# A fused attention and mixture-of-experts layer on one core: the last round's order table is replaced, and the closing stage is worked off inside it by chunks

## Chip, cores and metric

The kernel runs on one core of a Trainium2 chip. The metric is the device time of one execution in microseconds (us); the median of several is taken. Its engines are TensorE (PE), VectorE (DVE), ScalarE (ACT), GpSimd (POOL) and SyncE (SP), which only issues DMAs here.

## What is computed

T = 4096 tokens of D = 256 features, 16 heads of 16, 8 experts of 1024 hidden units, 2 experts per token, float32.

```python
x  = query                                     # (1, 4096, 256)
xn = layernorm(x)
# causal attention on xn
q, k, v = split(xn @ in_proj.T)                # 16 heads of 16
a = softmax(q @ k.T / 4 + causal_mask) @ v
attn = a @ out_proj.T
# mixture of experts on xn, capacity C = 1280 per expert
gates, idx = top_k(softmax(xn @ wg), 2); gates /= sum(gates)
buf[pos] = xn                                  # pos: slot of token and choice
y = silu(buf @ fc1.T + b1) @ fc2 + b2          # per expert
res = xn + gates[0] * y[pos[0]] + gates[1] * y[pos[1]]
ffn = (res - mean) * rsqrt(var + 1e-5) * gamma + beta
return x + attn + ffn
```

## The kernel before, in words

A **front** (8 chunks of 512 tokens) norms x, stores xn to DRAM (`xn_d`), makes q, k, v and the logits of the experts, and finds each token's slot (`pos`).

Then come 8 **rounds**. Round r does attention heads 2r and 2r+1 and expert r. Each round is a list of steps, written out by hand as a string: `FIRST_ORDER` for round 0, `ORDER` for 1 to 6, `LAST_ORDER` for 7. Every engine walks the same list and does its own share of each step, in that order; digits behind a letter are PSUM banks. The steps:

- M (head, tile, block): scores on PE (L932), then a DVE reduction for the row maximum (L1223). N, R: the maxima of a chunk are put together, turned and sent by SyncE into rows of the operand `q_op` (L503). Four chunks of M of each round are done in the round before, so the last round has 208 M, not 288.
- S (chunk, head, block): scores again, turned (L954), exp on ACT (L783). V: four S tiles times v, eight matmuls (L984). O: at the end of a chunk of 512 tokens ACT copies the sums (L789), PE turns them (L845), DVE divides (L1248 to L1252) and SyncE stores them to `ao_d`.
- F: the steps of the expert in slabs of 256 slots: X (turn a gathered slab), H (first layer), Y (second layer). G: its activation on ACT (L800, L804) and POOL (L686, L688). POOL gathers the next slab by indirect DMA (L660); DVE adds the bias at the last Y of a slab (L1264, L1267), SyncE stores it to `y_d`. Each round has 5 slabs.

Then comes the **back**, over 8 chunks. POOL gathers two rows of `y_d` for each token (`pool_gather`, L706, 64 indirect DMAs into `rows_g`, which lies over `v_all`, `q_op0` and `k_op0`). DVE's T (`group_residual`, L1202 to L1207) makes the residual and its statistics, U (`group_norm`, L1212) subtracts the mean and multiplies by gamma. POOL makes the reciprocal deviation (`pool_rstd`, L712, L714) and adds beta to x (`add_beta`, L718). PE (`pe_back`) turns the attention output read from `ao_d` (L845), adds x + beta through a matmul with the unit matrix (L1070) and multiplies by wo (L1077); ACT copies between them (`act_back`, L831). DVE (`dve_back`, L1290) multiplies by the deviation and adds, SyncE stores. The first eight T and U stand in the last round's list, behind its last R, the second but last O and the last Y; the others follow in the list `LATE`. On DVE five T come ahead of chunk 7's O so.

Of the kernel before, what the change touches and what calls it, by code (L numbers as in the profile page):

```python
# [10 lines left out]
ALU = mybir.AluOpType  # L11
# [32 lines left out]
EARLY = 8  # L44
# [11 lines left out]
LEAD = 4  # L56

# [40 lines left out]
    "M0S1S2S3M4S5M6F0M1M2S4M3S6S5M1VS2S3M0S4M1M6VM5S2M3S0F14S6FM5M2FM3FM0S6FS5S2VS3S6M0M5FS2FS3FM0M6M2M5VVGM3M0GS6"  # L98
    "S1F25FS4S6S3FS1S0M4O6VS3M1M4S0FM6FFS3S1M0M4FS6FM3M0M1GM4F6GO3VVS0M2F14FM6S3FS2S5FS0M6FM3FS2M5M6FS0FS3M2M5VGGV"
    "M0S6F32S5M1FFS0FS4M1S6M5FM0M4FS6FS1S5VVS6M0FM1S5S4FS0FM6S5FS1M4S6S0FM5M4VS1S6M5S0VM4S1FM5M6S0FS1FM4S5M0FS6VVS1"  # L100
    "M5S4M6S0F23FM1M5FS4M6S0M1FFS5FM4S6S0M1FFGGM5M6R4VM0M1S5M6S2M4VM0S3S1S5F6M2M4M3S1S0S5VO2S4S6F31M0S5VS2M4FS6FS0"
    "M5M4VS2S6FM0S5M4FFS2S6M0FS5M4FGGM2M0VVS6M4M5S2F03FFS1FM4S6M5FM2S1FM4S6FS5M1FM2S6FM4M5FM1M6FFM2M4VM5S1FS6M2FS4"
    "M1M5FM6FM2S4VVM1S5S6S4F03FM2S5FM1S6M4FFS2M5S6FM1FS4FM2M5M6M1O4GF2GR5VVM6M0M1S4F52FFS6M3S0FFS4M1S6M3FFS0FM4M6S1"
    "S3VGVM0S1F34FS6S5FM0FS1S6FM5M0FS1FM6S5FS0M1GFM5M6FM0M1VVS5M6S2M0FFM1M5S6FFS2S0M1M6FS5FS2S1VS0S6M5M2S1S3VS4S0M5"
    "S6M1S2VM3M4S5S0S1S6VF23S5S4M0S1VS6S5FM0S4S1FFM6S5M0VS4M1FS6M5FS0M4FM1S6FGM5M0F4O6R1VVM5M0GS2S6F14FFS5M0FS3M2F"
    "M6M0FS5S3FS2S6VVS5FF03M2FM6FFFGFGS5S2M1FM6FS4S5M1FM2S6FS4FM1FM5M2S6M4VVS1M5S6M2FS4FM5S1S2M6FFS4S5S1VM6S2M4S5S0"
    "S3VS1M2S6S5S4M0VM3S2S1S6S0M5VM4S3F25M1S6FS0M4FS3M6FM1M0FFM4M3FFM6M1M0M4VVGGS3M6S1S2S0M4M5S6O3S1S4S2M5VM0M6M3S1"
    "S5S4VS2M0F16M5S4FS3M2S0FM4M5FS3VVR2FS0S4S3FS5S2FS0FFS4S3VVFS5FS2S0S4S3FS5FS2FS0VS4S3FS5S2VS0S4FS3S5VS2S0S4S3V"
    "S1S6S5S2VS0S4S3S1VS6S5S2S0O4VS3S1S6S5VS4S2S0S3VS1S6S5S4VS2S0S3S1VS6S5S4S2VS0S3S1S6VS5S4S2S0VS3S1S6S5VVO4"
# [21 lines left out]

class Plan:


    def __init__(self, order, lead_in, lead_out):
# [10 lines left out]
        }  # L146
        streams = {k: iter(v) for k, v in streams.items()}
# [3 lines left out]
        while i < len(order):  # L151
# [3 lines left out]
            for h in range(2):  # L155
                if i < len(order) and order[i].isdigit():
                    key = x[:-1] + (h,) if x[0] in "HY" else x
# [53 lines left out]
def free_at(x, nth, plan):  # L211
# [34 lines left out]
def build(nc, x, wqkv, wo, wg, w1, b1, w2, b2, gamma, beta, out):  # L246
    with ExitStack() as ctx:  # L247
# [14 lines left out]
        ao_d = dram("ao_d", (T, D))  # L262

# [31 lines left out]
        wo_sb = sb("wo_sb", [P, DC, D])  # L295
        gam, bet = sb("gam", [P, D]), sb("bet", [P, D])
# [19 lines left out]
        def view(a, n, dt=F32):  # L316
# [1013 lines left out]
```

## Times and profile before

| | us |
|---|---|
| median of 3 runs | 2214.56 (2213.94 to 2216.12) |
| the profiled execution | 2215.14 |
| its span | 2213.4 |
| PE, DVE, ACT, POOL busy | 2055.4, 1691.3, 1541.8, 685.0 |
| end of the last round's attention on PE | 2072.5 |
| first and last gather of the back | 2051.0, 2132.9 |

The span is shown in the page in 40 slices of 55.3 us:

```profile
PE   6938999999999999999999999999999999999437
PEld 4524566566656665565556665666566656665125
DVE  5446987878878887888888887888788878776453
ACT  3403778687887788777878777877877887887400
POOL 3066324133303231142304321333032311322762
PEclk9965999999999999999999999999999999999768
DMA  5793210022112221122203111221122111000544
```

Each digit is the busy share of a slice in tenths, PEclk the clock that PE was granted. The first slices are the front, the last three hold the end of round 7 and the back. Matmuls overlap on PE, so the busy times of its groups can't be added; the distance from one start to the next is what a step takes.

### The profile page before, as it was taken

The page shows a single profiled execution, that of the slowest core. Times are in us where ns is not written, and L with a number is a line of the kernel's source. Part 1 is how long each engine was busy: PE and PEld are TensorE (multiplying, and loading weights), DVE is VectorE, ACT ScalarE, POOL GpSimd, SP SyncE. Part 2 cuts the span into 40 slices and gives each one's busy share as a digit, 9 for nine tenths or more (in the row PEclk, how much of TensorE's full clock was granted, in tenths as well). Part 3 has the DMA queues.
Part 4 walks back from the last instruction along what each step waited for, and adds up shares of the span by engine and source line. Part 5 has one row for each costly group of instructions (what it writes and reads, how often), then busy time and mean ns, then how long its engine had stood idle before and what let it go on. Part 6 is the DMA issues. An engine that isn't in the chain of part 4 may idle for free. (4 is left out here: it accounts for less than half of the span.)

```text
span 2213.4 us, 44608 instructions
## 1 busy us (share of the span) xinstructions
PE 2055.4 (93%) x17544; PEld 1249.0 (56%) x17544; DVE 1691.3 (76%) x3186; ACT 1541.8 (70%) x3258; POOL 685.0 (31%) x638
## 2 busy tenths in 40 slices
PE   6938999999999999999999999999999999999437
PEld 4524566566656665565556665666566656665125
DVE  5446987878878887888888887888788878776453
ACT  3403778687887788777878777877877887887400
POOL 3066324133303231142304321333032311322762
PEclk9965999999999999999999999999999999999768
DMA  5793210022112221122203111221122111000544
GB/s 190 258 139 32 56 38 18 8 53 46 31 30 41 44 46 30 25 44 36 54 14 57 31 36 30 48 46 31 30 47 43 41 30 33 18 18 12 174 132 138
DMA packets 104240, 123.57 MB, mean 56 GB/s; under 512 B 44818, under 2 KB 80148, under 8 KB 102500
## 3 DMA queue, kind: packets, MB, share of 16 engines
q1 hardware_dynamic: 94948, 101.56, 20.6%
q0 software_dynamic: 9088, 19.22, 3.6%
q8 instruction: 136, 2.23, 0.5%
q14 instruction: 68, 0.56, 0.1%
HBM read 80.30 MB, written 39.92 MB: 54 GB/s over the span
## 5 line engine op out<-in xcount | busy, mean ns | idle before, releaser
L1223 DVE TENSOR_REDUCE part<-bank 128x1 f32<-128x512 f32 (+3 forms) x2304 | 1356.1, 640 | 318.1 <-PE bank L932 228.2
L783 ACT ACTIVATE zone<-bank 128x512 f32<-128x512 f32 (+3 forms) x2304 | 1156.1, 572 | 423.5 <-PE bank L954 252.9
L932 PE MATMUL bank<-k_op,q_op 48*128 48x512 f32 (+3 forms) x2304 | 834.8, 490 | 23.5 <-DMA k_op<-qk_d 16.3
L954 PE MATMUL bank<-q_op,k_op 50*128 50x512 f32 (+3 forms) x2304 | 816.3, 475 | 16.9 <-DMA q_op<-rows 16.9
L984 PE MATMUL bank<-zone,v_op 128*17 128x512 f32 (+3 forms) x4608 | 568.5, 567 | 3.9 <-ACT zone L783 3.4
L954 PEld LDWEIGHTS bank<-q_op,k_op 50*128 50x128 f32 x2304 | 352.1, 187 | 255.5 <-issue 112.8
L686 POOL TENSOR_TENSOR tanh<-tanh,zone 128x512 f32<-128x512 f32 x160 | 205.3, 1283 | 897.1 <-ACT tanh L804 896.8
L932 PEld LDWEIGHTS bank<-k_op,q_op 48*128 48x128 f32 x2304 | 354.1, 189 | 214.6 <-issue 110.5
L1016 PE MATMUL bank<-slab_xt,w_sb 64*128 64x256 f32 x2560 | 399.7, 381 | 0.1
L1030 PE MATMUL bank<-w_sb,zone 64*128 64x256 f32 x2560 | 395.3, 380 | 0.6 <-POOL zone L688 0.6
L1030 PEld LDWEIGHTS bank<-w_sb,zone 64*128 64x128 f32 x2560 | 289.1, 187 | 29.7 <-issue 7.0
L1016 PEld LDWEIGHTS bank<-slab_xt,w_sb 64*128 64x128 f32 x2560 | 287.3, 187 | 23.8 <-issue 2.3
L688 POOL TENSOR_TENSOR zone<-tanh,zone 128x512 f32<-128x512 f32 x160 | 204.7, 1279 | 12.5
L984 PEld LDWEIGHTS bank<-zone,v_op 128*17 128x17 f32 x4608 | 87.0, 95 | 177.3 <-issue 106.2
L800 ACT ACTIVATE zone<-bank,b1h_sb 128x256 f32<-128x256 f32 x320 | 135.6, 482 | 13.9 <-PE bank L1016 12.4
L804 ACT ACTIVATE tanh<-bank,b1h_sb 128x256 f32<-128x256 f32 x320 | 137.1, 496 | 0.0
L660 POOL DMA_INDIRECT slab_x<-xn_d,slot_cur x82 | 80.2, 978 | 147.0 <-PE bank L845 125.9
L935 PE MATMUL bank<-tab_m,eye 64*128 64x128 bf16 x512 | 97.9, 234 | 0.0
L831 ACT ACTIVATE zone<-bank 128x512 f32<-128x512 f32 x16 | 8.7, 594 | 122.2 <-PE bank L845 122.2
L960 PE MATMUL bank<-tab_s,eye 64*128 64x128 bf16 x512 | 91.0, 219 | 0.0
L958 PE MATMUL bank<-tab_s,eye 64*128 64x64 bf16 x512 | 84.8, 203 | 0.0
L937 PE MATMUL bank<-tab_m,eye 64*128 64x64 bf16 x512 | 81.6, 193 | 0.0
(121 smaller groups left out, 1293.2 us busy)
## 6 DMA issues: line engine op xcount, KB each, us to landing
qk_d<-zone SPq DMA_DIRECT2D x16, 1024.0 KB, 5.4
q_op<-qk_d SPq DMA_DIRECT2D x48, 256.0 KB, 6.2
k_op<-qk_d SPq DMA_DIRECT2D x48, 256.0 KB, 6.1
y_d<-y_sb SPq DMA_DIRECT2D x40, 256.0 KB, 2.0
zone<-in_x SPq DMA_DIRECT2D x16, 512.0 KB, 6.5
w_sb<-in_w SPq DMA_DIRECT2D x32, 256.0 KB, 4.4
w_sb<-in_w SPq DMA_DIRECT2D x8, 1024.0 KB, 5.3
xn_d<-zone SPq DMA_DIRECT2D x8, 512.0 KB, 8.4
```

The lines of the kernel that those rows point to most:

```text
L686: g.tensor_tensor(tanh[:, m % 2], tanh[:, m % 2], z, ALU.mult).then_inc(gated, 1)
L688: g.tensor_tensor(z, tanh[:, m % 2], z, ALU.add).then_inc(hid_done, 1)
L783: s.activation(prob[:, k % P_SLOTS, off:], bank[plan.bank[x]][:, 0:CH - off], ACT.Exp).then_inc(s_done, 1)
L800: s.activation(hid[(r * SLABS + f) % 2][:, c8, :], z[:, v * D:(v + 1) * D], ACT.Identity, bias=b1h_sb[par][:, c8:c8 + 1], scale=0.5)
L804: last = s.activation(tanh[:, m % 2, v * D:(v + 1) * D], z[:, v * D:(v + 1) * D], ACT.Tanh, bias=b1h_sb[par][:, c8:c8 + 1], scale=0.5)
L932: last = t.matmul(o[:, 0:w], q_[own, i * P:(i + 1) * P], km[own, j * CH:j * CH + w], start=True, stop=True)
L935: t.matmul(o[:, w - P:w], eye[both, HALF:], tab_m[both, :], start=False, stop=False, skip_group_check=True)
L954: last = t.matmul(o[:, 0:CH - off], k_[own, b * P:(b + 1) * P], q[own, c * CH + off:(c + 1) * CH], start=True, stop=True)
L984: last = t.matmul(v_bank[VW * quad:VW * quad + OW, off:], v_op[par][:, b, h, :], prob[:, slot, off:], start=grp == 0 and not (c == 0 and b ...
L1016: last = t.matmul(bank[plan.bank["H", f, w, h]][:, v * D:(v + 1) * D], w1_sb[par][own, d % DC, d // DC, (2 * w + v) * P:(2 * w + v + 1) * ...
L1030: last = t.matmul(bank[plan.bank["Y", f, h]][:, j * D:(j + 1) * D], hid[buf][own, c8, j * P:(j + 1) * P], w2_sb[par][own, c8, :], start=c8 ...
L1223: v.tensor_reduce(part[:, h, i, j:j + 1], bank[plan.bank[x]][:, 0:w], AX.X, ALU.max).then_inc(m_free, 1)
```

## The change

- `LAST_ORDER` is new. It has the same M, R, S, V, O, F and G, in another order: the last Y is step 433 of 801 (it was 702 of 769). New letters in it are T and U as above, B (chunk's attention output turned on PE, ACT copies it) and C (projection by wo on PE, addition and store). There is no separate back on PE, ACT, DVE and SyncE any more; `GROUPS` and `LATE` are gone.
- O of the last round writes its 32 features straight beside the other 224 of the chunk, which are read back from `ao_d` into `bao` at the start of the round (chunks 0 to 5; 6 and 7 later); `bao` of chunks 0 to 3 lies in `rows_g` of groups 6 and 7, so those gathers wait for B of chunk 3.
- wo and gamma are loaded at the start of the last round, into the place of `v_op[0]`.
- x + beta is made in rounds 1 to 6, 2 tiles of 128 tokens at a time: at one O step SyncE loads x, at the next POOL adds, at the third SyncE stores to `xb_d`. Sixteen times. The back's PE matmul by the unit matrix is gone.
- POOL's part: gathers, deviation, and now the scaling by it and the addition of x + beta (`scale_and_add`), two passes of 128 x 1024 a chunk.

The plan and SyncE's share:

```diff
 FIRST, PLAN, LAST = Plan(FIRST_ORDER, 0, LEAD), Plan(ORDER, LEAD, LEAD), Plan(LAST_ORDER, LEAD, 0)
-GROUPS = [("T", 0), ("T", 1)] + [x for i in range(NB - 2) for x in (("T", i + 2), ("U", i))] + [("U", NB - 2), ("U", NB - 1)]
...
+        def beta_step(r, c):
+            k, phase = divmod(NC * (r - 1) + c, 3)
+            return (k, phase) if 0 < r < ROUNDS - 1 and k < NT // 2 else (k, None)
...
+            def begin_last():
+                sp.wait_ge(pv_done, P_SLOTS // GROUP + (ROUNDS - 1) * N_V)
+                sp.dma_start(wo_sb, wo.rearrange("(c p) f -> p c f", p=P)).then_inc(late_dma, 16)
+                sp.dma_start(gam, gamma.rearrange("(a d) -> a d", a=1).broadcast_to([P, D])).then_inc(late_dma, 16)
+                for i in range(2):
+                    load_xn(i)
+                for i in range(2):
+                    sp.wait_ge(ao_store[i], 16 * ((ROUNDS - 1) * NC // 2 + 1))
+                for c in range(6):
+                    load_ao(c)
...
                     if x[0] == "T":
-                        reload_xn(x[1])
-                    if x[0] == "R":
+                        i = x[1]
+                        sp.wait_ge(b_res, N_RES * (i + 1))
+                        if i + 2 < NB:
+                            load_xn(i + 2)
+                        if i >= 2:
+                            sp.wait_ge(b_beta, i - 1)
+                            load_x_beta(i)
+                    elif x[0] == "B" and x[1] in (4, 5):
+                        sp.wait_ge(b_turn, x[1] + 1)
+                        load_ao(x[1] + 2)
+                    elif x[0] == "C":
+                        i = x[1]
+                        sp.wait_ge(b_out, i + 1)
+                        sp.dma_start(out_t[:, i * BT:(i + 1) * BT, :], rows_g[:, i, 1]).then_inc(b_store, 16)
+                    elif x[0] == "R":
...
-                    elif x[0] == "O":
+                    elif x[0] == "O" and not last:
                         c = x[1]
+                        k, phase = beta_step(r, c)
+                        if phase == 0:
+                            if k:
+                                sp.wait_ge(xb_store, 16 * k)
+                            sp.dma_start(xb[:, :, :], x_t[:, 2 * k:2 * k + 2, :]).then_inc(xb_load, 16)
+                        elif phase == 2:
+                            sp.wait_ge(xb_done, k + 1)
+                            sp.dma_start(xb_t[:, 2 * k:2 * k + 2, :], xb[:, :, :]).then_inc(xb_store, 16)
                         rows_out.reach(row_count(x, r, plan))
...
+                        if last and f == SLABS - 1:
+                            sp.wait_ge(f_ready, ROUNDS * N_F)
+                            sp.wait_ge(xb_store, 16 * NT // 2)
+                            load_x_beta(0)
+                            load_x_beta(1)
```

POOL in the rounds:

```diff
-                    if x[0] == "X":
+                    if x[0] == "O" and beta_step(r, x[1])[1] == 1:
+                        k = beta_step(r, x[1])[0]
+                        wait(xb_load, 16 * (k + 1))
+                        g.tensor_tensor(xb[:, :, :], xb[:, :, :], bet[:, :].unsqueeze(1).broadcast_to([P, 2, D]),
+                                        ALU.add).then_inc(xb_done, 1)
+                    elif x[0] == "X":
```

POOL behind the rounds:

```diff
+            def scale_and_add(i):
+                wait(b_rstd, 2 * i + 2)
+                wait(b_norm, i + 1)
+                g.tensor_tensor(rows_g[:, i, 0], rows_g[:, i, 0], b_dev[:, i, :].unsqueeze(2).broadcast_to([P, BT, D]),
+                                ALU.mult).then_inc(b_scaled, 1)
+                wait(b_scaled, i + 1)
+                wait(b_load[i % 2], 16 * (i // 2 + 1))
+                g.tensor_tensor(rows_g[:, i, 0], rows_g[:, i, 0], bx[i % 2], ALU.add).then_inc(b_beta, 1)
+
+            for i in range(NB + 1):
+                if i < NB:
+                    if i == 6:
+                        wait(b_turn, 4)
+                    pool_gather(i)
+                if i >= 2:
+                    for k in (i - 2,) if i < NB else range(NB - 2, NB):
+                        pool_rstd(k)
+                        scale_and_add(k)
```

PE's share of B and C:

```diff
+                    elif kind == "B":
+                        i = x[1]
+                        by_kind["W"].reach(row_count(("O", i), r, plan))
+                        o = [take_bank(("B", i, h), plan, r) for h in range(2)]
+                        for j in range(BT):
+                            for d in range(DC):
+                                a = (j * DC + d) % (CH // P) * P
+                                last = turn(o[j * D // CH][:, a:a + P], bao[i][:, j, d * P:(d + 1) * P], ident[:, :])
+                        last.then_inc(b_turn, 1)
+                    elif kind == "C":
...
+                            for j in range(h * BT // 2, (h + 1) * BT // 2):
+                                for d in range(DC):
+                                    last = t.matmul(o[:, j * D % CH:j * D % CH + D], baot[i % 2][:, j, d * P:(d + 1) * P],
+                                                    wo_sb[:, d], start=d == 0, stop=d == DC - 1, skip_group_check=True)
```

DVE's share of O and C:

```diff
+                        if plan is LAST:
+                            dve.wait_ge(*ao_loaded(c))
+                            to = bao[c][:, :, (ROUNDS - 1) * 2 * DH:]
+                        else:
+                            ao_stores[b].reach(16 * (r * (NC // 2) + c // 2 + 1))
+                            to = ao_sb[:, b]
...
+                    elif kind == "C":
+                        i = x[1]
+                        dve.wait_ge(b_beta, i + 1)
+                        dve.wait_ge(b_proj, i + 1)
+                        for h in range(2):
+                            own = slice(h * BT // 2, (h + 1) * BT // 2)
+                            last = v.tensor_tensor(rows_g[:, i, 1, own].rearrange("p j d -> p (j d)"), bank[plan.bank["C", i, h]][:, :],
+                                                   rows_g[:, i, 0, own].rearrange("p j d -> p (j d)"), ALU.add)
+                        last.then_inc(b_out, 1)
```

The steps of the new list from the last M on, in words: B2, V, R7, T3, U3, C1, B3, C2, O5; then T4, B4, U4, C3, T5, T6, B5, C4, U5, O6, U6, T7, U7 between the S and V of chunk 7; and at the end V of chunk 7, B6, O7, C5, B7, C6, C7.

## Rows read from the trace of the kernel before

**Rows 1.** Timeline of PE, last round's end; columns: start, length (us), engine, line, operands, idle before.
```profile
2047.61 0.73 PE L954 MATMUL bank<-q_op,k_op 50*128 50x512 f32 x4
2048.27 1.05 PE L984 MATMUL bank<-zone,v_op 128*17 128x512 f32 x8
2049.25 0.73 PE L954 MATMUL bank<-q_op,k_op 50*128 50x512 f32 x4
2050.26 1.05 PE L984 MATMUL bank<-zone,v_op 128*17 128x512 f32 x8 [0.27 <-ACT zone L783]
...
2053.87 0.66 PE L845 MATMUL bank<-ident,o_sb 128*128 128x128 f32 x4
2054.45 1.05 PE L984 MATMUL bank<-zone,v_op 128*17 128x512 f32 x8
...
2071.88 0.66 PE L845 MATMUL bank<-ident,o_sb 128*128 128x128 f32 x4 [0.73 <-ACT o_sb L789]
2112.55 1.97 PE L845 MATMUL bank<-ident,zone 128*128 128x128 f32 x8 [40.01 <-DVE ao_sb L1252]
```

**Rows 2.** Windows: start:end, length, busy of PE PEld DVE ACT POOL, granted clock, DMA share, GB/s.
```profile
1780.00:1800.00 20.00, 20.00 (x197) 12.66 (x195) 15.91 (x35) 14.26 (x27) 0.00 (x0) 1.00 0.04 14
...
2060.00:2080.00 20.00, 10.95 (x96) 3.34 (x96) 10.26 (x32) 11.08 (x26) 15.24 (x16) 0.85 0.70 224
2080.00:2100.00 20.00, 0.00 (x0) 0.00 (x0) 13.15 (x40) 0.00 (x0) 15.31 (x16) 0.50 0.48 151
```

**Rows 3.** Chain that ended last; columns: start, length (us), what.
```profile
2204.47 3.47 PE bank L1077 x16
```

**Rows 4.** Timeline of DVE from the last slab to the end.
```profile
2046.51 0.69 DVE L1264 TENSOR_TENSOR y_sb<-bank,b_sb 128x512 f32<-128x512 f32 x1 [11.89 <-PE bank L1030]
...
2082.99 1.67 DVE L1202 SCALAR_TENSOR_TENSOR keep<-keep,gate,w_sb 128x256 f32<-128x256 f32 x4 [5.12 <-DMA keep<-y_d,pos]
2084.70 1.67 DVE L1204 SCALAR_TENSOR_TENSOR keep<-keep,gate 128x256 f32<-128x256 f32 x4
...
2088.26 1.67 DVE L1212 SCALAR_TENSOR_TENSOR keep<-keep,b_mean_var,gam 128x256 f32<-128x256 f32 x4
...
2151.17 1.66 DVE L1290 SCALAR_TENSOR_TENSOR zone<-keep,b_dev,bank 128x256 f32<-128x256 f32 x4
...
2159.16 3.77 DVE L1212 SCALAR_TENSOR_TENSOR keep<-keep,b_mean_var,gam 128x256 f32<-128x256 f32 x4
...
2207.96 1.66 DVE L1290 SCALAR_TENSOR_TENSOR zone<-keep,b_dev,bank 128x256 f32<-128x256 f32 x4 [5.53 <-PE bank L1077]
```

**Rows 5.** Timeline of POOL from the first gather of the back.
```profile
2050.99 0.98 POOL L706 DMA_INDIRECT keep<-y_d,pos  x1 [23.23 <-DMA y_d<-y_sb]
...
2131.93 0.94 POOL L706 DMA_INDIRECT keep<-y_d,pos  x1 [0.30 <-issue]
...
2137.62 0.23 POOL L712 TENSOR_SCALAR b_dev<-b_mean_var 128x4 f32<-128x4 f32 x1
2137.94 1.05 POOL L714 TENSOR_TENSOR b_dev<-b_dev,half 128x4 f32<-128x4 f32 x1
...
2151.74 2.36 POOL L718 TENSOR_TENSOR zone<-zone,bet 128x1024 f32<-128x1024 f32 x1 [8.75 <-DMA zone<-in_x]
...
2159.74 2.51 POOL L718 TENSOR_TENSOR zone<-zone,bet 128x1024 f32<-128x1024 f32 x1 [4.08 <-DMA zone<-in_x]
```

**Rows 6.** Timeline of DVE where the last round begins.
```profile
1872.22 0.66 DVE L1252 TENSOR_TENSOR ao_sb<-o_sum,rden 128x128 f32<-128x128 f32 x1
```

**Rows 7.** Timeline of SyncE's queue, the same stretch.
```profile
1856.70 0.94 SPq L464 DMA_DIRECT2D w_sb<-xn_d  x2
```

**Rows 8.** DMA issues by line: KB each, median us to landing.
```profile
zone<-ao_d SPq DMA_DIRECT2D x8, 512.0 KB, 5.3
```

**Rows 9.** Timeline of PE, its first matmuls.
```profile
16.46 1.94 PE L845 MATMUL bank<-ident,zone 128*128 128x128 f32 x8 [16.46 <-DVE zone L1115]
```

**Rows 10.** Page, part 5; its heading: busy, mean ns, idle before, releaser.
```profile
L1223 DVE TENSOR_REDUCE part<-bank 128x1 f32<-128x512 f32 (+3 forms) x2304 | 1356.1, 640 | 318.1 <-PE bank L932 228.2
```

More of the change, by code:

```diff
@@ L42 @@
 OW = DH + 1
-EARLY = 8
 LOADS = 2
@@ L103 @@
[L103 to L107, printed above, removed]
@@ L146, in __init__ @@
         }
+        if plan_ends(order):
+            streams.update({k: [(k, i) for i in range(NB)] for k in "TUBC"})
         streams = {k: iter(v) for k, v in streams.items()}
@@ L690, in _ @@
             gather(0, 0, True)
+            wait(const_dma, 16 * 3)
             turned_slabs = Waits(pool, f_ready, wait=wait)
@@ L701, in _ @@
             wait(v_ready, ROUNDS)
+            wait(m_ready, (ROUNDS - 1) * N_M)
+            wait(s_ready, (ROUNDS - 1) * N_S)
             def pool_gather(i):
@@ L714, in pool_rstd @@
                 g.tensor_tensor(b_dev[:, i], b_dev[:, i], half[:, :], ALU.pow).then_inc(b_rstd, 1)
-            def add_beta(i):
-                wait(b_load[i % 2], 32 * (i // 2 + 1))
-                g.tensor_tensor(bx[i % 2], bx[i % 2], bet[:, :].unsqueeze(1).broadcast_to([P, BT, D]), ALU.add).then_inc(b_beta, 1)
-            for i in range(NB):
-                pool_gather(i)
-            add_beta(0)
-            add_beta(1)
-            for i in range(NB):
-                pool_rstd(i)
-                if i >= 3:
-                    add_beta(i - 1)
-            add_beta(NB - 1)
+            def scale_and_add(i):
[15 more added lines that the diff above has]
+                        scale_and_add(k)
         @block.scalar
@@ L806, in act_round @@
                         last.then_inc(g_act, 1)
+                    elif x[0] == "B":
+                        i = x[1]
+                        hidden.reach(ROUNDS * N_F)
+                        act.wait_ge(b_turn, i + 1)
+                        if i >= 2:
+                            act.wait_ge(b_proj, i - 1)
+                        for h in range(2):
+                            last = s.activation(baot[i % 2][:, h * BT // 2:(h + 1) * BT // 2].rearrange("p j d -> p (j d)"),
+                                                bank[plan.bank["B", i, h]][:, :], ACT.Copy)
+                        last.then_inc(b_aot, 1)
                     elif x[0] == "X":
@@ L824, in _ @@
             rounds(act_round)
-            def act_back(i, par):
-                act.wait_ge(b_turn, i + 1)
-                act.wait_ge(b_proj, i + 1)
-                for h in range(2):
-                    last = s.activation(baot[par][:, h * BT // 2:(h + 1) * BT // 2].rearrange("p j d -> p (j d)"),
-                                        bank[h][:, :], ACT.Copy)
-                last.then_inc(b_aot, 1)
-            with act.Fori(0, NB // 2) as n:
-                for par in range(2):
-                    act_back(2 * n + par, par)
         @block.tensor
@@ L1280, in _ @@
             rounds(dve_round)
-            def dve_back(i):
-                n, par = i // 2, i % 2
-                dve.wait_ge(b_proj, i + 3)
-                dve.wait_ge(b_store[par], 16 * n + 16)
-                dve.wait_ge(b_rstd, 2 * i + 2)
-                for j in range(BT):
-                    o = bank[2 + 2 * par + j * D // CH][:, j * D % CH:j * D % CH + D]
-                    last = v.scalar_tensor_tensor(bout[par][:, j], rows_g[:, i, 0, j], b_dev[:, i, j:j + 1], o,
-                                                  ALU.mult, ALU.add)
-                last.then_inc(b_out, 1)
-            for x in LATE:
-                if x[0] == "T":
-                    group_residual(x[1], x[1] // 2, x[1] % 2)
-                elif x[0] == "U":
-                    group_norm(x[1])
-                else:
-                    dve_back(x[1])
 def kernel(**inputs):
```

149 lines of the change are left out of this document (55 added, 94 removed).

## The prediction

> **What bounds the kernel now.** I first read the stretches. In the rounds PE is busy without a gap at the full granted clock, 20.00 of 20 us from 1780 on. Behind it the kernel has a back of its own: from 2080 to 2100 us PE does nothing, at a granted clock of 0.50 [rows 2]. Then PE's timeline. The last transposes of attention end at 2072.5 (2071.88 + 0.66), and PE's next instruction comes at 2112.55, held by DVE's output step [rows 1]. Span minus 2072.5 is 140.9 us of back. Then the timelines of DVE and POOL. The back is first a run of 64 gathers on POOL, the first at 2050.99, after the last slab's store, the last ending at 2132.9 [rows 5]. DVE's residual groups wait for them, and DVE's output of chunk 7 sits behind five of these groups, until 2111. Last the chain: from about 2142 it runs through a load, beta, projection and a DVE pass, chunk by chunk, and ends with 3.47 us of projection [rows 3]. So the bound is PE up to 2072.5, then POOL's gathers, then a ring of small steps with little overlap.
>
> **What the new table does to the last round.** PE's steps of old work are the same: 208 M, 288 S, 72 V, 160 H and Y, 5 X, 8 O. New on PE are B and C. B is 8 transposes per chunk; O's four take 0.58 us from start to next start [rows 1], so 1.16, times 8 = 9.3 us. C is what L1077 did, 3.47 us [rows 3], times 8 = 27.8. The matmuls of x + beta through ident (L1070) fall away. Together 37.1 us on PE that was mostly idle time of the back before.
> What returns: at the end of the old round only S and V are left. Four S take PE 0.66 us and one V 0.98, together 1.64, but V to V is 1.99, since exp is late [rows 1]. Some ten such groups cost 3.2 us; B and C fill these holes.
> So with no new wait PE ends at 2072.5 + 37.1 - 3.2 = 2106.4.
>
> **New waits of DVE.** One M costs DVE 1356.1/2304 = 0.59 us [rows 10]. A T (residual and statistics of a chunk) is 5.3 us from its start to U's, a U 1.7, and C's addition two times 0.69 = 1.4, taking the addition of the slab for it, of equal shape [rows 4]. From the last Y to the last M the new table has 90 M, 3 T, 3 U, one O, one C: 53 + 16 + 5 + 1 + 1.4 = 76 to 77 us of DVE. PE in the same stretch: 211 M and S at 0.165 (0.66/4), 28 full V at 0.98, two short ones, 2 B, C, O: 70 us. DVE's M reductions are queued behind T and U, and PE's next M waits for the bank. The cost is between 0 (banks and backlog absorb it) and 12 (T0, U0 and T1 lie close together); I take the surplus, 7. Behind the last M it is the other way: 5 T, 5 U, 7 C, 3 O are 48 us of DVE beside 61 of PE.
> The second wait is at O of chunk 0. In the last round DVE writes its output beside six chunks read back from ao_d, and first waits for all six. SyncE is free for them at 1856.70 [rows 7]; ahead of them go wo, gamma and two xn loads, in all 4.2 MB. At the 224 GB/s of rows 2 that is 18.6 us, so 1875; at the same rate scaled from a DMA share of 0.70 to 1 it is 13 us, 1870; a lone load of this kind lands in 5.3 [rows 8]. Old O0 was at 1872.22 [rows 6]; the new table has 20 M and S and 3 V fewer ahead of it and 5 H and an X more, so about 3.6 us sooner, 1868.6. The wait is 1 to 7 us of DVE. Behind it are the M reductions, and PE waits once its banks are full: 0 to 6, I take 3.
> PE then ends at 2106.4 + 7 + 3 = 2116.4. What follows is not hidden: C's last addition 1.4, and from DVE's last instruction (2207.96 + 1.66 = 2209.6) to the end of the span 3.8 us of store [rows 4]. **PE's path: 2121.6.**
>
> **POOL's chain.** This is what could be late next. Up to the last Y the new table has 90 M, 139 S, 31 full and 3 short V and 2 O fewer than the old: 229 x 0.165 + 31 x 0.98 + 3 x 0.55 + 1.6 = 71.4 us (0.55: an estimate, V with half the columns). The last Y of the old round ended at 2046.4, just ahead of DVE's 2046.51 [rows 4]; so 1975.0, with the 3 us of above 1978.0. From there to the first gather is 4.6 us as now (2050.99). POOL's work from there: 64 gathers at 1.28 ((2132.87 - 2050.99)/64) = 81.9; eight times the power step, 0.23 + 1.05 and gaps, 1.34 = 10.7; and sixteen passes over 128 x 1024 (scale, and add x + beta) at 2.36 [rows 5] = 37.8. Sum 130.4, so 2113.0. It isn't free to run through: gathers 6 and 7 go into memory that B0 to B3 read, and each scaling needs DVE's U of its chunk. I walked the chain by the table; it is late nowhere by much, and I add 3: 2116, then 1.4 and 3.8. **POOL's path: 2121.2.**
> Two paths of equal length meet at the last addition, so their jitter adds; 1 us for it. Span 2122.5, and with the 1.74 around the profiled execution (2215.14 - 2213.4) **2124 us**. This execution is 0.6 over the median of 2214.56, which changes nothing.
>
> **Two engines at one memory.** At 2159.16 U's four instructions took DVE 3.77 us instead of 1.67, while POOL ran its addition of 2.51 us from 2159.74; but DVE's pass with an operand in PSUM at 2151.17 kept its 1.66 beside POOL's at 2151.74 [rows 4, 5]. So T's two passes and U (5.0 us a chunk) don't run beside a POOL pass. Of 40 us such DVE work and 37.8 of POOL in some 115 us, at random 40 x 37.8/115 = 13 us collide, and either one or the other waits. I count that at the 1 us above: most T stand before their own chunk's pass by data, and the delayed engine isn't always the late one.
> The Trainium skill (SBUF — State Buffer, section "SBUF: two separate sides") calls this pair of ports an exclusive lock: who starts first holds it for the whole instruction, and a DVE instruction with two SBUF inputs blocks fully against a GpSimd one that reads SBUF. By that rule the 13 us are all paid and the time is 2137, which is a rival below; the trace agrees with the rule, with 3.77 beside 1.67.
>
> **Rounds 1 to 6.** Sixteen times: a load of 256 KB, a POOL pass of 128 x 512 and a store. POOL is idle most of a round. SyncE gets up to two more issues and a wait at an O step, ahead of the output's store and of row loads and next round's loads behind it. The load is issued one O earlier, and the nearest two O stand 54 steps apart, at least 54 x 0.165 = 9 us of PE, where such a load lands in 5.3 [rows 8]. I cost it at 0, bounds -1 and +8 us (half a us of issue at 16 places). Its cover is POOL's idle time; if POOL stood behind a wait, SyncE would too. The front loses two loads that PE doesn't wait for (its first transposes wait for DVE [rows 9]): 0.
>
> **The rivals.**
> - *Nothing stalls* (0.20): T and U fit into bank slack and the six loads come in time. PE ends at 2106.4, POOL at 2110; 2109 to 2117 us, say 2114. For it: PE had no gap in rows 2's stretch of a round, with DVE at 15.9 of 20. Against: a DVE surplus of 7 us by the rows.
> - *The shared port is paid in full* (0.24): 2137, 2131 to 2150. For it: the 3.77 us. Against: collisions need both at once.
> - *The gathers are the bound* (0.10): gathers 6 and 7 start only after B3, T6 stands 15 steps behind T4 and DVE waits there with C3 to C7 behind it; ten to sixty us, 2150 to 2200. Against: PE needs C's banks only late.
> - *Slower* (0.03): POOL's x + beta sits behind a wait for PE and SyncE's queue behind it, each of the 16 times, so the rows of a chunk come late for its S. At the full landing of such a load, 5.3 us and more, that is 16 x 5.3 = 85, still faster; it decides from 90/16 = 5.6 us each on. With 7 us each: 2124 + 112 = 2236. Against: the load is issued 9 us ahead or more.
> - *Same* (0.01): that gathers can't start early at all, so the back keeps its length.
>
> **How the numbers follow.** The forecast, 2124 with 2117 to 2131, has 0.42. The range reaches over the first two rivals: 2109 to 2150, with 0.86 of the chance, less some for costs that no case has. A measurement of this kernel tells 0.2% (4.4 us) from no change. Faster 0.96, same 0.01, slower 0.03.
>
> **What would show it.** Last-round O7 on PE near 2108 and the span's last DVE instruction an addition of a projected chunk; the first gather near 1983 and 64 of them spread to about 2095; DVE waiting for the ao_d load at O0 by a few us; PE's idle near T0 and T1 with part's reductions as releaser; POOL busy almost throughout the last 130 us; T and U instructions of 2 to 4 us where POOL's passes lie; equal distances of O7 to O7 in rounds 2 to 6 as before. Wrong would be a PE hole over 10 us in the last 100, a gather that starts later than 1990, or rounds 1 to 6 longer by over 1 us each.

## The result, and the profile after

The changed kernel takes 2155.61 us (median of 4 runs, 2153.08 to 2156.16), the kernel before beside it 2215.11; the ratio is 0.9729, 95% interval 0.9712 to 0.9746. The profiled execution spans 2153.9 us. It is faster, but 31.6 us above the 2124 forecast and 5.6 above the upper end of the range.

The page of the kernel after, its span in 40 slices of 53.8 us:

```profile
PE   6937999999999999999999999999999999899997
DVE  5446987788877888888878788888888887656987
POOL 3057334132321422133313232142213331244666
PEclk9966999999999999999999999999999999999999
```

The two low slices of PE at the end are gone, and POOL's work lies in four slices instead of two. The end of the kernel, by windows (columns as in [rows 2]): from O of chunk 0 (O0) to the last Y, from there to the last M, and to the end; then shorter ones inside these.

```profile
1875.00:1990.20 115.20, 113.19 (x1027) 84.75 (x1029) 70.98 (x128) 71.73 (x159) 48.33 (x41) 0.97 0.06 18
1991.00:2077.00 86.00, 83.64 (x565) 36.78 (x561) 79.43 (x161) 63.66 (x129) 62.07 (x59) 0.92 0.40 117
2077.00:2154.00 77.00, 63.18 (x396) 36.94 (x395) 58.69 (x128) 38.87 (x80) 46.77 (x38) 0.96 0.46 146
...
1874.00:1882.00 8.00, 6.21 (x44) 4.98 (x46) 4.67 (x9) 1.31 (x3) 2.75 (x3) 0.57 0.00 1
...
2036.00:2052.00 16.00, 15.51 (x69) 6.41 (x69) 10.54 (x20) 9.64 (x20) 10.50 (x10) 0.57 0.26 76
...
2132.00:2138.00 6.00, 0.00 (x0) 0.00 (x0) 5.79 (x18) 0.00 (x0) 2.96 (x3) 0.91 0.28 81
2138.00:2152.00 14.00, 10.40 (x40) 8.77 (x40) 4.49 (x7) 1.09 (x2) 2.92 (x2) 0.80 0.27 91
```

Three things are to be seen. DVE is busy 79.4 of the 86 us between last Y and last M, where 76 to 77 were forecast. In three places PE ran at the lower granted clock (0.50 of full, the 1.2 GHz level of 1.2 and 2.4) for 7 to 14 us; the length follows from the window's clock, as (1 - 0.57) x 16 / 0.5 = 13.8 us in the one from 2036. And from 2132 to 2138 PE did nothing, 16 us before the end.

The timelines of DVE and then POOL show two of the causes (columns as in [rows 4]; the line that was L1202 is L1224 now, L1204 is L1226, L1212 is L1234):

```profile
1874.15 0.44 DVE L1276 TENSOR_REDUCE o_sum<-bank 128x136 f32<-128x272 f32 x1 [6.73 <-DMA w_sb<-ao_d]
...
2028.29 3.86 DVE L1224 SCALAR_TENSOR_TENSOR keep<-keep,gate,w_sb 128x256 f32<-128x256 f32 x4
2032.18 1.68 DVE L1226 SCALAR_TENSOR_TENSOR keep<-keep,gate 128x256 f32<-128x256 f32 x4
...
2120.44 5.47 DVE L1234 SCALAR_TENSOR_TENSOR keep<-keep,b_mean_var,v_op 128x256 f32<-128x256 f32 x4
2125.94 3.31 DVE L1224 SCALAR_TENSOR_TENSOR keep<-keep,gate,w_sb 128x256 f32<-128x256 f32 x4
2129.29 3.64 DVE L1226 SCALAR_TENSOR_TENSOR keep<-keep,gate 128x256 f32<-128x256 f32 x4
...
2137.24 1.47 DVE L1280 TENSOR_TENSOR w_sb<-o_sum,rden 128x128 f32<-128x128 f32 x1
2138.64 1.27 DVE L1294 TENSOR_TENSOR keep<-bank,keep 128x512 f32<-128x512 f32 x2
```

```profile
1995.28 0.98 POOL L743 DMA_INDIRECT keep<-y_d,pos  x1 [12.54 <-PE bank L992]
...
2028.63 2.45 POOL L760 TENSOR_TENSOR keep<-keep,zone 128x1024 f32<-128x1024 f32 x1
...
2120.83 1.89 POOL L756 TENSOR_TENSOR keep<-keep,b_dev 128x1024 f32<-128x1024 f32 x1
2122.80 2.43 POOL L760 TENSOR_TENSOR keep<-keep,zone 128x1024 f32<-128x1024 f32 x1
...
2138.82 2.35 POOL L760 TENSOR_TENSOR keep<-keep,zone 128x1024 f32<-128x1024 f32 x1 [0.26 <-DMA zone<-xb_d]
```

Groups of four DVE instructions that took 1.67 us in [rows 4] take 3.3 to 5.5 where they meet POOL's passes, and O7's division takes 1.47 instead of 0.29. POOL's own passes hardly change (1.9 to 2.1 us for the scaling, 2.35 to 2.5 for the addition). O0 stood 6.73 us for the `ao_d` loads. PE's timeline shows what these did to it:

```profile
1875.79 1.22 PE L1075 MATMUL bank<-slab_xt,w_sb 64*128 64x256 f32 x4 [5.90 <-DVE keep L1280]
...
2036.49 0.50 PE L992 MATMUL bank<-q_op,k_op 50*128 50x512 f32 x1 [1.29 <-DVE part L1245]
...
2138.77 1.97 PE L883 MATMUL bank<-ident,w_sb 128*128 128x128 f32 x8 [6.82 <-DVE w_sb L1280]
2140.53 8.64 PE L1051 MATMUL bank<-v_op,zone 128*128 128x256 f32 x32
```

B of chunk 7, with only the projections of chunks 6 and 7 behind it on PE, waits 6.82 us for O7, which DVE reaches only behind T7 and U7 of the table, and the stretched groups above stand right in front of it.

### The profile page after: what moved, and what is told of

It reads as the page before. It is cut to its first block and busy times, and to the rows that moved or that the text cites. A ratio compares the mean times of both kernels' runs of the same rounds, so it can differ in the third digit from the quotient of the medians.

```text
span 2153.9 us, 44430 instructions
## 1 busy us (share of the span) xinstructions
PE 2053.6 (95%) x17512; PEld 1248.7 (58%) x17512; DVE 1696.4 (79%) x3170; ACT 1542.8 (72%) x3258; POOL 720.3 (33%) x662
## 5 line engine op out<-in xcount | busy, mean ns | idle before, releaser
L970 PE MATMUL bank<-k_op,q_op 48*128 48x512 f32 (+3 forms) x2304 | 829.8, 489 | 22.4 <-DMA k_op<-qk_d 15.7
L1089 PE MATMUL bank<-w_sb,zone 64*128 64x256 f32 x2560 | 389.1, 381 | 2.4 <-POOL zone L721 1.5
L1089 PEld LDWEIGHTS bank<-w_sb,zone 64*128 64x128 f32 x2560 | 287.7, 187 | 33.6 <-issue 9.7
L1022 PEld LDWEIGHTS bank<-zone,v_op 128*17 128x17 f32 x4608 | 85.9, 95 | 172.9 <-issue 107.6
L654 POOL COPY v_op<-keep 128x1024 f32<-128x1024 f32 x8 | 8.6, 1072 | 214.4 <-PE bank L1022 214.3
```

Of the source, the lines that this page charges most:

```text
L970: last = t.matmul(o[:, 0:w], q_[own, i * P:(i + 1) * P], km[own, j * CH:j * CH + w], start=True, stop=True)
L1022: last = t.matmul(v_bank[VW * quad:VW * quad + OW, off:], v_op[par][:, b, h, :], prob[:, slot, off:], start=grp == 0 and not (c == 0 and b ...
L1089: last = t.matmul(bank[plan.bank["Y", f, h]][:, j * D:(j + 1) * D], hid[buf][own, c8, j * P:(j + 1) * P], w2_sb[par][own, c8, :], start=c8 ...
```

## The experiments

All times of the end are counted from DVE's last output step of round 6 (the last O of that round), from the profiled execution of each. "Middle" is last Y to last M, "last part" is last M to the end of the span; "dip" is for how many us the granted clock was 0.50 inside the middle.

| kernel | span | rounds 0 to 6 | O0 | last Y | middle | last part | end | dip |
|---|---|---|---|---|---|---|---|---|
| after | 2153.9 | 1625.0 | 22.4 | 138.4 | 86.2 | 76.8 | 301.4 | 13.7 |
| e1 | 2149.7 | 1626.7 | 15.9 | 130.2 | 83.5 | 76.2 | 289.9 | 6.8 |
| e2 | 2153.1 | 1625.2 | 19.6 | 136.7 | 82.0 | 75.9 | 294.6 | 3.4 |
| e3 | 2137.2 | 1622.8 | 21.6 | 136.5 | 79.2 | 66.7 | 282.4 | 0 |
| e4 | 2154.4 | 1621.4 | 22.4 | 138.3 | 85.0 | 77.0 | 300.3 | 10.2 |
| e5 | 2146.6 | 1624.9 | 15.9 | 130.2 | 86.1 | 71.3 | 287.7 | 13.7 |
| e6 | 2132.9 | 1624.6 | 15.9 | 130.2 | 79.2 | 67.6 | 276.9 | 0 |
| e7 | 2137.0 | 1625.0 | 15.9 | 130.2 | 79.1 | 66.7 | 276.0 | 0 |
| e8 | 2142.1 | 1620.9 | 15.9 | 130.1 | 80.6 | 77.2 | 288.0 | 0 |
| e9 | 2142.8 | 1626.2 | 15.9 | 130.1 | 84.8 | 71.3 | 286.3 | 10.2 |
| e11 | 2144.6 | 1626.4 | 15.9 | 130.2 | 85.9 | 71.6 | 287.7 | 13.7 |

"Rounds 0 to 6" is from DVE's second output step of round 0 to its last of round 6 (the expectations call the second the first); it is 1622.7 in the kernel before. That second one comes at 227.5 us in the profiled execution of the kernel after and at 230 to 236 in the others, though the front is the same in all, so the column "end" compares better than the spans do. e10 and e12 are told below, since their tables change the rounds too.

**e1, e2: the wait at O0.** e2 is the second part of this edit, e1 both:

```diff
-ao_load = [sem(f"ao_load{i}") for i in range(3)]
-            return (ao_load[0], 16 * 6) if c < 6 else (ao_load[c - 5], 16)
+ao_load = [sem(f"ao_load{i}") for i in range(NC)]
+            return ao_load[c], 16
...
             def begin_last():
-                (loads of wo, gamma, two of xn_d: stand first)
                 (waits for ao_store, six loads of ao_d)
+                (loads of wo, gamma, two of xn_d: stand last)
```

> Changed kernel with the wait at the last round's first O mended: the six loads from ao_d are issued ahead of wo, gamma and the two xn loads, and each chunk has a semaphore of its own. Theory (the wait for all six at chunk 0 cost PE 6.8 us of standing and 7 us at the half clock behind it, and all that follows starts later by this): DVE's wait of 6.7 us at O of chunk 0 is under 1 us, no window at clock 0.50 near 1876, last slab and first gather about 10 us earlier (1985 instead of 1995), 2145 us instead of 2155.6. Rival (the later part is tied to POOL's and DVE's own load, and gives slack back): first gather 10 earlier, but the end earlier by 0 to 5 us, 2151 to 2155. The dip of the clock at 2038 to 2051 stays in either.

> As the run before, but with the order of the loads alone; all six still count on one semaphore. If the 4.2 MB in front of it are what is late, the six (2.75 MB) land some 4 us sooner and DVE's wait falls from 6.7 to about 2.5 us, time 2150. If the six themselves are the bulk, the wait falls by under 2 us and the time is 2153 or more; then it is the single semaphore that costs.

e2's expectation puts 4.2 MB in front of the six loads. That is the size of all ten; 1.4 MB stand in front, 2.75 are the six.

Timelines of DVE, first e1 and then e2:

```profile
1874.95 0.44 DVE L1276 TENSOR_REDUCE o_sum<-bank 128x136 f32<-128x272 f32 x1 [0.24 <-PE bank L883]
```

```profile
1877.45 0.44 DVE L1276 TENSOR_REDUCE o_sum<-bank 128x136 f32<-128x272 f32 x1 [3.97 <-DMA w_sb<-ao_d]
```

With both, the wait is gone and O0 stands at 15.9 instead of 22.4; with the order alone 3.97 us of it stay. So it had both causes: loads of others in front, and one semaphore for six loads of which O0 needs one. From O0 to the last Y it is 116.0 us in the kernel after, 117.1 in e2 and 114.3 in e1: PE's stop also brought the lower clock there. The end came 11.5 us sooner in e1, of which the middle with its shorter dip is 2.7. Timed, e1 is 2151.01 us (4 runs, 2146.33 to 2154.31), ratio to the kernel before 0.9691, 0.9669 to 0.9714, which just meets the 0.9712 to 0.9746 of the kernel after; e2 2154.79 in one run. So the time alone doesn't show the 11.5 us, and it is the one that the rival of the expectation gave: front and rounds took 7.3 us more in e1's profiled execution. The gain is read from the trace.

**e3: POOL's passes read nothing.**

```diff
-g.tensor_tensor(rows_g[:, i, 0], rows_g[:, i, 0], b_dev[:, i, :]..., ALU.mult)
-g.tensor_tensor(rows_g[:, i, 0], rows_g[:, i, 0], bx[i % 2], ALU.add)
+g.memset(rows_g[:, i], 0.0)
+g.memset(rows_g[:, i], 0.0)
+g.memset(rows_g[:, i, 0, 0:2], 0.0)
```

> Changed kernel in which POOL's two passes over a chunk (times deviation, plus x + beta) are memsets of the same chunk, some 1.8 us each by the size of the front's memsets, 3.7 instead of 4.3 us a chunk, so the scaling and the addition of x + beta are left out. They read nothing. Port theory (a DVE instruction with two operands in the core's memory stands still while a POOL pass that reads it runs): none of DVE's groups of four takes over 1.7 us, 15 us less of DVE's time, and 10 us or more off the end, beside 5 us that POOL saves by being shorter: 2138 to 2145 us. Rival (a POOL pass of any kind blocks it, or the long groups have another cause): groups of 3 to 5 us stay, and the time falls by the 0 to 5 us of POOL alone, 2150 to 2156.

2138.92 us, one run. Timelines of DVE and of POOL in the same place as 2028.29 above:

```profile
2028.68 1.66 DVE L1226 SCALAR_TENSOR_TENSOR keep<-keep,gate,w_sb 128x256 f32<-128x256 f32 x4
2030.38 1.67 DVE L1228 SCALAR_TENSOR_TENSOR keep<-keep,gate 128x256 f32<-128x256 f32 x4
```

```profile
2027.42 1.81 POOL L757 MEMSET keep<- 128x2048 f32 x1
2029.29 1.81 POOL L760 MEMSET keep<- 128x2048 f32 x1
2031.15 0.53 POOL L762 MEMSET keep<- 128x512 f32 x1
```

POOL is as busy as before (4.15 us beside 4.35), and DVE's groups keep 1.67. The last part goes from 76.8 to 66.7 us. From last Y to the end it is 17.1 us less than in the kernel after (7.0 in the middle, whose dip is gone too, and 10.1 behind it). So what costs is less POOL's being late than POOL's reading while DVE reads two operands from SBUF. The Trainium skill (SBUF — State Buffer, section "SBUF: two separate sides") has this as an exclusive lock of a DVE instruction with two SBUF inputs against a GpSimd instruction that reads SBUF, held for a whole instruction. The 3.86 us of the kernel after, which is 1.67 and nearly one pass of 2.45, agrees with it, and so does the memset's 1.66.

**e4, e8: x + beta isn't made in the rounds.** e4 is the kernel after, e8 is e1, each with:

```diff
-            return (k, phase) if 0 < r < ROUNDS - 1 and k < NT // 2 else (k, None)
+            return k, None
...
-sp.dma_start(bx[i % 2], xb_t[:, i * BT:(i + 1) * BT, :])
+sp.dma_start(bx[i % 2], x_t[:, i * BT:(i + 1) * BT, :])
```

> Changed kernel without the making of x + beta in rounds 1 to 6: no loads, no POOL pass, no stores and waits there; the last round adds x alone, so beta is left out. In the changed kernel the front's end is 2.5 us earlier than before, but the last O of round 6 only 0.3 us. Theory (the sixteen triples cost 0.14 us each on the path): the last O of round 6 is at 1850.2 instead of 1852.5, and 2153 us. Rival (the rounds take up any lead at waits of their own): it stays at 1852.3 or later and the time at 2155.

> As e1_own_first, without the making of x + beta in rounds 1 to 6 (beta left out). From the first O of round 0 to the last of round 6 three kernels with it took 1625.0, 1626.7 and 1625.2 us and one 1622.8, without it 1621.4 and 1622.7. Theory (it costs 0.4 us a round): 1621 to 1623 here. Rival (spread between executions): 1625 or more.

2156.14 and 2143.85 us, one run each. e4's time says nothing, but the stretch of the rounds does: 1621.4 and 1620.9, beside 1622.8 to 1626.7 in the nine other kernels of the table. But the kernel before, without the sixteen steps too, has 1622.7. By the means, 1625.2 with them and 1621.7 without, they cost 3 to 4 us; by the nearest values nothing, by the farthest 6.

**e5, e9, e11: where T stands.** The table of the last round, in e5 with e1's edit, in e9 with e5's:

```diff
 e5, the end:
-...S3S6TS1VUS4S5S0S2S3VVB61O4C50B23C16C40
+...S3S6S1VS4S5S0S2S3VVB61O4TUC50B23C16C40
 e9, T of chunk 1:
-...M5M0S1S6TVS3S4S1S6VS3S4S1S6VM3S2S4S5VS1
+...M5M0S1S6VS3S4S1S6VS3S4S1S6VM3S2S4S5TVS1
```

> As e1_own_first, and in the last round's list T and U of chunk 7 stand behind O of chunk 7 instead of ahead of it. In e1 PE stands 6.8 us (2128.7 to 2135.6) for that O, which DVE reaches only after T7 and U7 (12.8 us with the stretched groups), and the last projections begin at the half clock. Theory (the place of O7 is a cost of its own): PE's hole goes, the last projection ends near 2138 instead of 2145, and then POOL's scaling and addition of chunk 7 ends last, since T7 and U7 begin 3 to 4 us later: span from the last O of round 6 to the end 287 instead of 289.9, 2148 us. Rival: T7 is on the critical chain anyway through POOL, so the end is the same or up to 3 us later, 2151 to 2154.

> As e5_o7_early, with T of chunk 1 eighteen steps later in the last round's list. In every profile so far with POOL's passes and full T and U, T1's first group takes 3.85 us instead of 1.67 (POOL's passes of chunk 0 run then), PE stands 1.3 us for a reduction behind it, and in five of six of them the granted clock falls to 0.50 right after for 5 to 14 us; in the three without that stretched group it does not. Theory (the stretched T1 makes PE's hole and the hole brings the half clock): first group of T1 1.7 us, no hole, no window at 0.50 between 2030 and 2055, from the last slab to the last M 79 to 81 us instead of 86.1, the time from the last O of round 6 to the end 281 us instead of 287.7. Rival (the fall of the clock there does not hang on this hole): the window at 0.50 stays, gain under 2.5 us.

e5: 2140.76 us (4 runs, 2137.44 to 2148.38), ratio to the kernel before 0.9651, 0.9625 to 0.9678. e9: 2142.74 (2138.44 to 2145.01), 0.9667, 0.9644 to 0.9690. O7 ahead of T7 and U7 takes PE's stop away and 4.9 us off the last part (76.2 to 71.3), not more, since another chain is then the last. The end of DVE's timeline in e5:

```profile
2136.41 2.48 DVE L1294 TENSOR_TENSOR keep<-bank,keep 128x512 f32<-128x512 f32 x4
2141.13 1.29 DVE L1294 TENSOR_TENSOR keep<-bank,keep 128x512 f32<-128x512 f32 x2 [2.24 <-POOL keep L760]
```

The last addition waits for POOL's pass on chunk 7, which waits for T7's statistics. The medians of e1 and e5 lie 10 us apart and their ends only 2.2, since e5's profiled execution was the slowest of its four, with a dip of 13.7 us beside e1's 6.8. e9's later T shortens T1's group from 3.86 to 2.87 us and PE's hole from 1.29 to 0.95, and the dip stays. e11 takes POOL's scaling of chunks 6 and 7 to ScalarE on top of e9:

```diff
+                        if i >= NB - 2:
+                            act.wait_ge(b_rstd, 2 * i + 2)
+                            act.wait_ge(b_norm, i + 1)
+                            for j in range(BT):
+                                last = s.activation(rows_g[:, i, 0, j], rows_g[:, i, 0, j], ACT.Copy, scale=b_dev[:, i, j:j + 1])
```

> As e9_t1_later, with the scaling of chunks 6 and 7 by the deviation moved from POOL to ACT, which has nothing to do there. Theory (POOL's reads of the memory stretch DVE's last groups, and the end hangs on them): POOL's chunk 6 is 1.9 us shorter, O7's last pass no longer 2.05 us, the end 1 to 3 us sooner than e9. Rival: ACT's four instructions are no shorter and add a hop between engines; within 1 us.

2144.80 us (2141.59 to 2146.36), 0.9677, 0.9656 to 0.9697; the last part is 71.6 beside 71.3, so nothing is gained.

**e6, e7: how much is load, how much is the port.** e6 is e1 with three of four tiles left out of both passes of T and of U on DVE; e7 is e1 with e3's memsets.

```diff
-                for j in range(BT):
+                for j in tiles:        # (BT - 1,) for T's two passes and for U
```

> As e1_own_first, but the three DVE passes of T and U over two operands in the core's memory are made for one tile of 128 tokens of the four in a chunk only; for the others the weighting of the second expert, the residual and the norm are left out. That takes 3.75 us of each chunk off DVE, 30 us in all. Theory (the M reductions stand behind T and U, and PE behind them): from the last slab to the last M 74 us or less instead of 86, no window at the half clock near 2038, last O of round 6 to the end 268 to 275 us instead of 289.9. Then POOL's own chain is what is left: 130 us from the first gather, at some 2124 plus 5. Rival (it is the clock and the port alone that cost, not DVE's load): the dip near 2038 stays and the gain is under 10 us.

> As e1_own_first, with POOL's two passes as memsets (scaling and x + beta left out). Alone the memsets took 19 us off the time from the last O of round 6 to the end, and the loads' wait 11.5. Theory (two separate costs): both come off, 301.4 - 30 = 271 us. Rival (they overlap, one fills the slack of the other): 280 us or more.

2134.64 and 2138.73 us, one run each. The windows of last Y to last M and of the rest, e6 and then e7:

```profile
1986.00:2065.30 79.30, 78.20 (x569) 34.88 (x565) 66.56 (x134) 63.20 (x129) 60.67 (x58) 1.00 0.41 125
2065.30:2133.00 67.70, 60.36 (x396) 34.93 (x395) 34.41 (x83) 38.65 (x80) 46.74 (x39) 0.98 0.52 169
```

```profile
1990.00:2070.00 80.00, 78.93 (x575) 35.92 (x573) 77.96 (x163) 63.15 (x129) 60.26 (x60) 1.00 0.41 123
2070.00:2140.00 70.00, 60.66 (x398) 35.05 (x396) 46.56 (x128) 38.70 (x81) 47.94 (x44) 0.97 0.50 164
```

e6 takes 11 us of work from DVE in the middle (66.56 beside 77.96), and the middle is 79.2 as in e7. So the load of T and U doesn't set it. PE is busy 78 to 79 us of it in both, so PE's steps look like what sets it; no run took PE's work away. The e7 run leaves DVE all its work and ends at 276.0, e1 at 289.9: the lock, with the dip that goes with it, is 13.9 us, 4.4 in the middle and 9.5 in the last part (POOL's shorter work, 0.2 us a chunk, is in it).

**e10, e12: fewer places on PE.** The rest of the question was why O0 to last Y takes 114.3 us where the prediction's steps give 106.4. The idea was that an M and an S whose operands lie in opposite halves of the partitions share a place on PE when they stand side by side, so that a step taken away is worth less than its price alone. The edit moves F, an expert step, ahead of up to three M or S, so that more of them stand side by side: in e10 in all three tables on top of e9, in e12 in those of rounds 0 to 6 alone.

```diff
-...S4FM2FS5M0M1S4FS2FM5M0VM4GS1F25M0F...
+...S4FFM2S5M0M1FS4S2FM5M0VM4GS1F25M0F...
```

> As e9_t1_later, with expert steps in all three order tables put ahead of one to three M or S steps so that two M or S of opposite halves of the array stand side by side more often: the number of such places (a pair or a single counts one) falls by 24 in the first table, 26 in the middle one (six rounds) and 10 in the last, 190 in all. In the stretch from O0 to the last slab the old table has 223 such places and the new one 115, and PE's time for them is 55.7 and 29.7 us by my sums, 0.25 us each in both. Theory (PE pays by place, not by matmul): up to 47 us less, 40 of it in rounds 0 to 6. Rival (a matmul costs the same wherever it stands among expert steps, 0.13 to 0.16): within 5 us of e9.

> The kernel of e9 (own semaphores, own order of loads, O7 ahead of T7, first group of T1 later) with short transposed-value steps (V with half the columns) joined into whole ones by moving keys and scores steps in the tables of rounds 0 to 6 alone; the table of the last round is that of e9. e10, with all three tables changed, took 18.5 us off the stretch from the first O of round 0 to the last O of round 6 (1626.2 to 1607.7) and was 35 us longer behind it (286.3 to 321.6), O0 at 37.4 instead of 15.9. Theory 'the last round's own table did that': first O to last O near 1608, O0 at 15.9 behind the last O of round 6, span some 18 us under e9's, so a time near 2124 us, 0.958 of the kernel before. Rival 'the lead is borrowed': a shorter round hands its unfinished steps, or its late loads, to the next one, and the last round pays it back: O0 again at 30 or more, time 2140 to 2160.

Two statements in e12's expectation are mistaken. It calls the moved steps parts of V; they are F, as above. And its 1607.7 and 286.3 to 321.6 come from taking an earlier O of round 6 for the last one, as the timeline of DVE in e12 shows, where O0 (which writes `keep`) is the third:

```profile
1841.57 0.29 DVE L1280 TENSOR_TENSOR ao_sb<-o_sum,rden 128x128 f32<-128x128 f32 x1
...
1878.98 0.29 DVE L1280 TENSOR_TENSOR ao_sb<-o_sum,rden 128x128 f32<-128x128 f32 x1
...
1894.88 1.02 DVE L1280 TENSOR_TENSOR keep<-o_sum,rden 128x128 f32<-128x128 f32 x1
```

Read rightly, rounds 0 to 6 take 1645.1 us in e10 and 1646.1 in e12 (1878.98 - 232.87), against 1626.2 in e9; O0 follows 15.9 us behind in all three, and the end is at 284.2, 287.4 and 286.3. So the new tables cost 19 to 20 us in seven rounds and give nothing in the last. The times agree: e10 2162.45 us (ratio 0.9756, 0.9736 to 0.9777), e12 2166.5 (0.9769, 0.9745 to 0.9793). One window in the rounds, e9 and then e12:

```profile
400.00:1800.00 1400.00, 1389.32 (x12553) 843.75 (x12551) 1164.90 (x2107) 1105.10 (x2313) 391.05 (x333) 1.00 0.21 43
```

```profile
400.00:1800.00 1400.00, 1389.12 (x12403) 833.61 (x12401) 1145.50 (x2083) 1090.93 (x2293) 387.50 (x331) 1.00 0.21 43
```

PE is as busy in both and gets through 150 matmuls fewer in e12. Busy time can't see this loss, since matmuls overlap; their count in a window can. What the nearer F steps cost PE isn't settled.

The count gives another price for the steps that were taken out. From O0 to the last Y in the kernel before, and then in e9:

```profile
1872.00:2046.00 174.00, 173.95 (x1580) 110.91 (x1582) 128.45 (x224) 140.94 (x299) 54.60 (x46) 1.00 0.06 16
```

```profile
1872.50:1986.70 114.20, 112.98 (x1049) 84.10 (x1042) 71.78 (x129) 75.29 (x169) 54.37 (x46) 1.00 0.11 34
```

That is 9.08 and 9.19 matmuls a us. The 531 that left are worth 531/9.08 = 58.5 us at the average of their own stretch, and 59.8 were gained. This is one stretch and an average over unlike matmuls: it fits, and it doesn't show why a step is worth less there.

**The half clock.** e8 has the same hole in PE as the kernel after and no dip. Its PE timeline and the window behind the hole:

```profile
2029.82 0.50 PE L991 MATMUL bank<-q_op,k_op 50*128 50x512 f32 x1 [1.27 <-DVE part L1244]
```

```profile
2028.00:2044.00 16.00, 14.73 (x104) 6.28 (x102) 15.72 (x34) 13.36 (x28) 12.41 (x12) 1.00 0.32 92
```

e9, with a smaller hole, has it for ten us behind:

```profile
2032.59 0.49 PE L970 MATMUL bank<-k_op,q_op 48*128 48x512 f32 x1 [0.95 <-DVE part L1245]
```

```profile
2033.00:2043.00 10.00, 10.00 (x49) 4.15 (x48) 6.41 (x14) 4.94 (x11) 5.48 (x7) 0.51 0.35 112
```

The runs without any hole there (e3, e6, e7) had no dip. The kernel after has holes of 0.90 us (to 2089.76) and 1.10 us (to 2115.28) too, and its clock stays at 1.00 over both. Over all runs the middle is 79.1 to 80.6 us and half the length of the dip: 86.2 with 13.7, 83.5 with 6.8, 82.0 with 3.4, 84.8 with 10.2. e5's timed runs lie 11 us apart, the kernel after's 3. The mean granted clock of each is on record, and it goes with the time: e5's spans of 2135.7, 2135.9, 2142.1 and 2146.6 us had 0.980, 0.979, 0.978 and 0.976, and 0.004 of the span is 8.6 us. So most of that spread is the clock; in which stretch isn't on record. No run tried to fill the hole alone, so its part in the dip stays open.

## Why the prediction was wrong, point by point

The direction and the main mechanism came out as argued: the back's work went into the last round, and most of its time with it. Several costs were too small, one was seen and discounted, and what was said to set the middle was wrong. The span is 31.4 us over the 2122.5 of the sum. Front and rounds cancel (the front was 2.5 us shorter in this execution, rounds 0 to 6 2.3 longer). The parts:

- **"I count that at the 1 us above"** is the step that failed most. The port was priced at 13 us by the random overlap and then counted at 1, since "most T stand before their own chunk's pass by data, and the delayed engine isn't always the late one". Six groups of T and U and O7's division were stretched, by 15 us in all, and DVE was the delayed one each time: it issues four short instructions where POOL issues one long pass, and waits out the pass. In the last part DVE was the late engine. e3 puts it at 10 us there (76.8 to 66.7, where the prediction's steps give 66.6, 2121.6 - 1978.0 - 77), e1 less e7 at 9.5. With the dip of the middle, which went with it in e3 and e7, it is 17.1 us (after less e3, behind the last Y) and 13.9 (e1 less e7). The rival "paid in full" had this price right, and by itself it would have given 2137.
- **"So 1975.0", the last Y**, 7.8 us too early. The step behind it is 229 M and S at 0.165 and 31 V at 0.98, prices from groups at the end of the old round, where PE waited for exp [rows 1]. Among expert steps they are worth less: the 67.8 us of the prediction behind O0 were 59.8. The average of their own stretch, by matmuls, gives 58.5. That M and S share places, which I took for the reason, isn't supported by e10 and e12, and why the steps are worth less stays open.
- **"0 to 6, I take 3" for O0.** DVE waited 6.73 us, inside its 1 to 7, PE stood 5.9 us, and then PE had the lower clock to 1881. It cost about 8, so 5 more: the wait was at its upper end and the clock behind it had no term. The place of O0 without the wait was right: 15.9 us behind the last O of round 6, forecast and in e1.
- **"I take the surplus, 7" for DVE between last Y and last M.** 77 us were forecast, 79.1 to 80.6 are measured without a dip. The number held within 2 to 3 us by luck, since its reason didn't: e6 took 11 us of DVE's T and U away and the stretch stayed at 79.2. PE, put at 70 us there, was busy 78 to 79 in e6 and e7, so here its steps were priced too low.
- **The clock** wasn't in the sum at all. The 13.7 us at 0.50 in the middle are 7 us. The prediction's sign of being wrong was a PE hole over 10 us, and the longest of the last 100 was 6.82; the dip came behind one of 1.29.
- **Rounds 1 to 6 at 0, bounds -1 and +8**: 3 to 4 (e4, e8), inside them and barely out of the spread.
- **POOL's chain** was 130.4 us and 3; from the first gather to the end of the last pass it took 145.9 (1995.28 to 2141.17), 14 of it waiting for DVE's U1, U2, T3 and T7. The first gather came at 1995.28, past the 1990 that was named as a sign of being wrong, and the last at 2118.39 instead of near 2095. It held others up little all the same: DVE waited once for a gather, 0.97 us, and its end hangs on POOL only in e5 and the kernels built on it.

7.8, 5, 2, 7 and 10, less the 1 that the sum had for the port and for jitter, make 31 for the 31.4 looked for; the parts overlap at the dips, so the sum is good to some 2 us.

Not foreseen, though the table showed it: T7 and U7 ahead of O7. That is 4.9 us (e5), part of the 10 above, since without the lock (e7) the same order gives 66.7. e5 has the lowest median of the versions that leave nothing out, with own semaphores for the `ao_d` loads, these first, and O7 ahead of T7. Its ratio to the kernel before, 0.9625 to 0.9678, doesn't meet that of the kernel after, 0.9712 to 0.9746; those of e9 and e11 do meet e5's, so these three can't be told apart.

## What to carry over

When work of GpSimd that reads SBUF is moved beside VectorE's two-operand work, add up the passes that can meet and charge them to the engine with the shorter instructions (here VectorE); discount that only where that engine has slack at that place. Price steps that are taken out of a busy stretch by the matmuls per us of that stretch, not by a row from another stretch where the engine waits (this fitted in the one case here). And give every load that an early step needs its own semaphore, and look in a hand-written order for a step of the last chain (here O7) that queues behind work which this chain doesn't wait for.

## What the runs showed of the hardware

- The lower clock (0.50 of full, the 1.2 GHz level) came behind PE holes as short as 0.95 and 1.29 us (e9, the kernel after) and lasted 10.2 and 13.7 us, while PE was busy nearly throughout; behind one of 1.27 us (e8) and behind 0.90 and 1.10 us (the kernel after) it didn't come.
- POOL's memset of 128 x 2048 (1.81 us) leaves a DVE group with two SBUF operands at 1.67 us (e3), POOL's passes over 128 x 1024 that read make it 3.3 to 5.5. DVE's two additions with one operand in PSUM kept 0.64 us each beside such a pass (2138.64 and 2138.82).
- Two tables with the same steps, at 99.2% PE busy both (e9, e12), differ by 1.2% in matmuls done.
